# Causal attention scores made twice with 32-row by 64-column tiles, the maxima fed back as a row of the queries

## The diff under test

Queries are taken in chunks of 64. The scores are made twice, from the transposed queries and keys as they stand (no block-diagonal tile), with tiles of 32 rows (one head) by 64 columns, eight to the array. First with queries on partitions, into a four-bank tile `nat`, from which VectorE takes only the maxima. One 32x32-block transpose and sixteen DMAs put the negated maxima into a spare row of the transposed queries, against which the keys hold a one. Then with keys on partitions, in a two-bank tile `t_ps`, where the scores come out less their maxima; one activation takes the exponentials of two heads of each half and writes them where the values' matmuls read them, so that the transposes of the probabilities, the block-diagonal queries and the four value DMAs are gone. The rest of the front works in one bank, `bank7`. The line matmuls of layer A are 128 wide instead of 384, the buffers are four deep, and the pipeline of the two layers has more stages. Not shown: the moves of the same operations to new buffers and semaphores, and the set-up of the masks.

```diff
-UNITS = ((7,), (6,), (5,), (4,), (3, 2), (1, 0))
-NU = len(UNITS)
+QC = 64
+NC = T // QC
+DEPTH = 4
+ONE = DH + 6
...
-        slots = [ctx.enter_context(nc.psum_tensor(f"slot{k}", [P, G, T], F32)) for k in range(2)]
-        bank4, bank5, bank6, bank7 = (ctx.enter_context(nc.psum_tensor(f"bank{k}", [P, 512], F32))
-                                      for k in range(4, 8))
+        nat = ctx.enter_context(nc.psum_tensor("nat", [P, 4, 512], F32))
+        t_ps = ctx.enter_context(nc.psum_tensor("t_ps", [P, 2, 512], F32))
+        bank6, bank7 = (ctx.enter_context(nc.psum_tensor(f"bank{k}", [P, 512], F32)) for k in (6, 7))
+        bank4, bank5 = t_ps[:, 0], t_ps[:, 1]
...
+        def causal_pipeline(eng, step, layer):
+            def on_at(i):
+                return lambda s: 0 <= i - s < NB
+            lo = 2 * DEPTH
+            for i in range(-1, lo):
+                step(i, i % DEPTH, on_at(i))
+            with eng.Fori(lo, NB - 4, DEPTH) as i:
+                for k in range(DEPTH):
+                    step(i + k, k, lambda s: True)
+            for i in range(NB - 4, NB + 6):
+                step(i, i % DEPTH, on_at(i))
+        def key_chunk(jc):
+            return T - QC * jc, 2 * R * (T * jc - QC * jc * (jc - 1) // 2)
...
+            def maxima_in(n, m):
+                sp.wait_ge(S("ntr"), n + 1)
                 carry(sp)
-                if seen(nf - 1):
-                    sp.wait_ge(S("pv"), nf - 1)
+                for r in range(R):
+                    row = W * r + ONE
+                    for j in range(2):
+                        for half in range(2):
+                            rows = QC * j + W * half + r
+                            to = qT[row:row + 1, m, 2 * j:2 * j + 2].rearrange("p k (c h w) -> p (k c) h w", c=NC, h=2)
+                            sp.dma_start(to[:, :, half], negmax_T[rows:rows + W - R + 1:R]).then_inc(S("neg"), 16)
...
-            def values_in(nf, par):
-                sp.wait_ge(S("v_out"), nf + 1)
-                for r in range(R):
-                    rows = slice(W * r, W * r + W)
-                    sp.dma_start(v_blk[rows, par, r], vj[rows]).then_inc(S("v_blk_in"), 16)
...
-            def queries_in(nf, par):
-                sp.wait_ge(S("qT_out"), nf + 1)
-                if seen(nf - 1):
-                    sp.wait_ge(S(f"score{NU - 1}"), nf - 1)
...
+                neg_s, st_s, xr_s = ((3, 5, 2), (2, 5, 2))[layer]
+                if layer == 1 and on(-1):
+                    load(*at_stage(-1))
+                if on(neg_s):
+                    maxima_in(*at_stage(neg_s)[1:])
...
-            def score(u, n, par):
-                if u == 0:
-                    pe.wait_ge(S("q_blk_in"), 64 * (n + 1))
-                    pe.wait_ge(S("kT_out"), n + 1)
-                if seen(n + 1 if u >= 2 else n):
-                    pe.wait_ge(S(f"exp{(u - 2) % NU}"), n + 1 if u >= 2 else n)
-                for j, c in enumerate(UNITS[u]):
-                    ps, keys = scores_of(slots[u % 2][:], u, j), W * (c + 1)
-                    for g0, g1 in ((0, 2), (2, 4)) if len(UNITS[u]) == 1 else ((0, 4),):
-                        mm(ps[:, g0:g1, W * c:keys], ident_bf[:], mask_bf[:, g0:g1],
-                           start=True, stop=False, skip_group_check=True)
-                        for g in range(g0, g1):
-                            last = mm(ps[:, g, 0:keys], q_blk[:, par, g, c].rearrange("p r w -> p (r w)"),
-                                      kT[:, par, g if layer == 0 else 0, 0:keys],
-                                      start=False, stop=True, skip_group_check=True)
-                last.then_inc(S(f"score{u}"), 1)
...
+            def masks(out, mask, rows, r, j, half):
+                mm(out, sel[rows, 32 - 32 * half:96 - 32 * half], mask[rows, half], start=(half == 0), stop=False,
+                   skip_group_check=True, tile_position=(W * r, QC * j))
+            def natural_scores(c, n, m):
+                if c == 0:
+                    pe.wait_ge(S("q_out"), 2 * n + 2)
+                    pe.wait_ge(S("k_out"), 2 * n + 2)
+                if seen(4 * n + c):
+                    pe.wait_ge(S("max"), 4 * n + c)
+                carry(pe)
+                keys = QC * (c + 1)
+                for half in range(2):
+                    for r in range(R):
+                        for j in range(2):
+                            masks(nat[QC * j:QC * j + QC, r, 0:2 * keys].rearrange("p (k s) -> p k s", k=2)[:, :, QC * c:keys],
+                                  nat_mask, slice(W * r, W * r + W), r, j, half)
+                for k in range(2):
+                    for r in range(R):
+                        for j in range(2):
+                            rows, g = slice(W * r, W * r + W), 2 * j + k
+                            last = mm(nat[QC * j:QC * j + QC, r, keys * k:keys * k + keys],
+                                      qT[rows, m, g, QC * c:QC * c + QC], kT[rows, m, g if layer == 0 else 0, 0:keys],
+                                      start=False, stop=True, skip_group_check=True, tile_position=(W * r, QC * j))
+                last.then_inc(S("nat"), 1)
+            def key_scores(jc, rp, n, m):
+                if jc == 0 and rp == 0:
+                    pe.wait_ge(S("neg"), 256 * (n + 1))
+                if seen(8 * n + 2 * jc + rp):
+                    pe.wait_ge(S("e"), 8 * n + 2 * jc + rp)
+                carry(pe)
+                qs = key_chunk(jc)[0]
+                for half in range(2):
+                    for r in (2 * rp, 2 * rp + 1):
+                        for j in range(2):
+                            masks(t_ps[QC * j:QC * j + QC, r % 2, 0:2 * qs].rearrange("p (k s) -> p k s", k=2)[:, :, 0:QC],
+                                  key_mask, slice(W * r, W * r + W), r, j, half)
+                for k in range(2):
+                    for r in (2 * rp, 2 * rp + 1):
+                        for j in range(2):
+                            rows, g = slice(W * r, W * r + W), 2 * j + k
+                            last = mm(t_ps[QC * j:QC * j + QC, r % 2, qs * k:qs * k + qs],
+                                      kT[rows, m, g if layer == 0 else 0, QC * jc:QC * jc + QC], qT[rows, m, g, QC * jc:T],
+                                      start=False, stop=True, skip_group_check=True, tile_position=(W * r, QC * j))
+                last.then_inc(S("t"), 1)
+            def values(jc, n, m):
+                pe.wait_ge(S("e"), 8 * n + 2 * jc + 2)
+                if jc == 0:
+                    pe.wait_ge(S("v_out"), n + 1)
+                    if seen(n):
+                        pe.wait_ge(S("added"), n)
+                qs, p0 = key_chunk(jc)
+                for what in range(2):
+                    for k in range(2):
+                        for r in range(R):
+                            w = ones_blk[:, k] if what else v_blk[:, m, jc, r, k]
+                            at0 = p0 + qs * (2 * r + k)
+                            last = mm(bank6[W * r:W * r + W, T * what + QC * jc:T * what + T], w, pT[:, m % 2, at0:at0 + qs],
+                                      start=(jc == 0 and k == 0 and what == 0), stop=(jc == NC - 1 and k == 1),
+                                      skip_group_check=True, tile_position=(0, W * r))
+                if jc == NC - 1:
                     last.then_inc(S("pv"), 1)
...
+            def line_points(n, m):
+                pe.wait_ge(S("qk_out"), n + 1)
                 for t in range(NT):
+                    last = mm(bank7[:, P * t:P * t + P], xnT[:, m, P * t:P * t + P], w_p[:].rearrange("p a h c -> p (a h c)"),
+                              start=True, stop=True)
+                last.then_inc(S("L_ps"), 1)
+            def values_of(n, m):
+                pe.wait_ge(S("pl"), n + 1)
+                for jc in range(NC):
+                    for j in range(2):
+                        mm(bank7[QC * j:QC * j + QC, QC * jc:QC * jc + QC], xnT[:, m, QC * jc:QC * jc + QC],
+                           w_v[:].rearrange("p (r c) -> p r c", r=R)[:, :, 2 * DH * j:2 * DH * j + 2 * DH],
+                           start=True, stop=True, skip_group_check=True, tile_position=(0, QC * j))
                 for t in range(NT):
+                    last = mm(bank7[:, T + D * t:T + D * t + D], xqT[:, m, P * t:P * t + P], w_int[:],
                               start=True, stop=True, skip_group_check=True)
                 last.then_inc(S("v_ps"), 1)
...
+                if layer == 0:
+                    do(line_points, 1)
+                    do(key_scores, 4, 3, 0)
+                    do(values_of, 1)
+                    do(values, 4, 0)
+                    if on(2):
+                        queries_T(0, base + i - 2, (m - 2) % DEPTH, on(1))
+                    do(key_scores, 4, 3, 1)
+                    do(values, 4, 1)
+                    if on(2):
+                        queries_T(1, base + i - 2, (m - 2) % DEPTH, on(1))
+                    do(key_scores, 3, 0, 0)
```

(217 more changed lines are left out.)

737 lines of the change are left out of this document (308 added, 429 removed).

## The computation

```python
# layer A (first causal layer), x: (32, 256, 128), after a layer norm
qkv = (x @ Wqkv + bqkv).reshape(B, T, 3, H, dh)
std_logits = einsum('bhid,bhjd->bhij', q, k) * dh ** (-0.5)
p1 = (x @ W1p).reshape(B, T, H, 4);  p2 = (x @ W2p).reshape(B, T, H, 4)
lines = p1[..., PI] * p2[..., PJ] - p1[..., PJ] * p2[..., PI]     # 6 per head, then normalised
logits = std_logits + einsum('bhic,bhjc->bhij', lines, lines @ J6.T) * plucker_scale
attn = softmax(where(causal, -inf, logits))
x1 = x + (attn @ v) @ Wout + bout + quantized_linear(x)
# layer B (second causal layer): one latent, many query heads, one key/value head
latent = x @ Wc_down;  q = latent @ Wq_up;  k, v = split(latent @ Wkv_up)
x2 = x1 + (softmax(where(causal, q k / sqrt(8), -inf)) @ v) @ Wc_proj
# then twice: window attention (8 heads of 64, window 64) and a gated FFN
```

## Where the time went without the edit

| what | value |
|---|---|
| time, median of three | 3135.99 us |
| profiled execution, its own time | 3133.97 us |
| its span | 3132.2 us |
| PE / DVE / ACT / POOL busy, whole span | 90% / 71% / 56% / 41% |
| layer A, 20 to 830 us: PE busy, DVE busy, granted clock | 732.54 us, 628.34 us, 0.92 |
| layer A, two token transposes of neighbouring batches start at | 649.85 us and 676.35 us |
| layer B, 1150 to 1350 us: PE busy, DVE busy, granted clock | 192.50 us, 150.79 us, 1.00 |
| layer B, 1100 to 1200 us: batches (reciprocals of 128x256) | 5 |

### Its profile

One profiled execution on the slowest core, in us unless ns is written; L12 is line 12 of the kernel. 1 busy time (PEld: TensorE's weight loads), 2 busy tenths in 40 slices (PEclk: granted clock), 3 DMA queues, 4 the chain that ended last, 5 costly groups with the idle time before them and its releaser, 6 DMA issues.

```text
span 3132.2 us, 90638 instructions
## 1 busy us (share of the span) xinstructions
PE 2833.0 (90%) x33666; PEld 2171.3 (69%) x33666; DVE 2222.3 (71%) x4412; ACT 1749.0 (56%) x4644; POOL 1280.2 (41%) x971
## 2 busy tenths in 40 slices
PE   5999899999879999999879999998897999999799
PEld 4777777777657777777746666665774666666577
DVE  5777777777657777777757777775665777777566
ACT  2444444444435555555457777776335777777633
POOL 4333333333200000000057767764225776776544
PEclk8999999999879999999989999999998999999999
DMA  2111111112122222222121111111232111111133
GB/s 45 36 35 35 36 36 35 35 36 38 30 45 52 50 50 49 52 50 50 34 61 34 38 34 37 35 38 28 76 82 57 34 39 34 37 37 35 29 106 106
DMA packets 485614, 141.52 MB, mean 45 GB/s; under 512 B 351008, under 2 KB 476000, under 8 KB 485536
## 3 DMA queue, kind: packets, MB, share of 16 engines
q1 hardware_dynamic: 468128, 132.08, 19.2%
q10 hardware_dynamic: 17408, 8.39, 0.9%
HBM read 52.04 MB, written 29.36 MB: 26 GB/s over the span
## 4 chain that ended last, share of the span: by engine, by line
PE 60%; DVE 12%; ACT 9%; DMA 8%; issue 6%; SPq 3%; POOL 1%; DVEq 0%; ACTq 0%; POOLq 0%
PE slot L666 13%; PE bank L935 8%; PE bank L685 7%; PE slot L909 5%; ACT wpT L1175 4%; PE slot L895 4%; DMA hs<-h_d 4%; PE slot L923 4%; PE slot L886 4%; DVE inv L1425 3%; ACT probs L1086 3%; DMA q_blk<-qT 3%; DVE pT L1301 2%; PE bank L959 2%; DVE negmax L1289 2%
## 5 line engine op out<-in xcount | busy, mean ns | idle before, releaser
L1086 ACT ACTIVATE probs<-slot,negmax 128x256 f32<-128x256 f32 (+7 forms) x2048 | 597.5, 390 | 648.1 <-DVE negmax L1289 647.9
L666 PE MATMUL slot<-kT,q_blk 128*128 128x256 f32 (+7 forms) x4096 | 715.0, 321 | 0.0
L666 PEld LDWEIGHTS slot<-kT,q_blk 128*128 128x128 f32 x4096 | 582.9, 193 | 35.1 <-issue 2.4
L1289 DVE TENSOR_REDUCE negmax<-slot 128x4 f32<-128x1024 f32 (+7 forms) x512 | 373.2, 749 | 172.8 <-PE slot L666 171.1
L556 POOL TENSOR_TENSOR rot<-rot 128x512 f32<-128x512 f32 x256 | 323.4, 1274 | 346.9 <-DVE rot L1512 339.9
L1301 DVE STREAM_TRANSPOSE pT<-probs 128x1024 f32<-128x1024 f32 (+7 forms) x512 | 379.4, 760 | 21.3 <-ACT probs L1086 21.2
L1169 ACT ACTIVATE wprobs<-slot,wbias,q_rn 128x128 f32<-128x128 f32 x1024 | 371.2, 476 | 4.7 <-DVE wbias L1539 4.7
L935 PE MATMUL bank<-w,hT 128*128 128x512 f32 x512 | 269.0, 630 | 0.9 <-ACT hT L1211 0.9
L1187 ACT ACTIVATE sq<-bank 128x512 f32<-128x512 f32 x256 | 155.5, 609 | 165.7 <-PE bank L935 156.9
L685 PE MATMUL bank<-pT,v_blk 128*32 128x256 f32 (+7 forms) x4096 | 241.3, 311 | 6.1 <-DVE pT L1301 6.1
L1534 DVE TENSOR_REDUCE wnegmax<-slot 128x8 f32<-128x1024 f32 x128 | 155.9, 1218 | 119.6 <-PE slot L886 119.6
(11 more groups left out here) (152 smaller groups left out, 5401.7 us busy)
## 6 DMA issues: line engine op xcount, KB each, us to landing
q_blk<-qT SPq DMA_DIRECT2D x256, 128.0 KB, 3.5
wv<-wv SPq DMA_DIRECT2D x128, 130.0 KB, 2.3
hx<-h_d SPq DMA_DIRECT2D x96, 128.0 KB, 2.4
v_blk<-vj SPq DMA_DIRECT2D x256, 32.0 KB, 1.9
x_d<-res SPq DMA_DIRECT2D x64, 128.0 KB, 1.9
h_d<-hy SPq DMA_DIRECT2D x64, 128.0 KB, 1.8
hs<-h_d SPq DMA_DIRECT2D x96, 64.0 KB
xt<-in_x SPq DMA_DIRECT2D x32, 128.0 KB, 2.1
```

The source lines that it names most:

```text
L666: last = mm(ps[:, g, 0:keys], q_blk[:, par, g, c].rearrange("p r w -> p (r w)"), kT[:, par, g if layer == 0 else 0, 0:keys], start=False, ...
L1086: last = nc.scalar.activation(scores_of(probs[:, u % 2], u, j)[:, g, 0:W * (c + 1)], scores_of(slots[u % 2][:], u, j)[:, g, 0:W * (c + 1)] ...
L1289: last = v.tensor_reduce(negmax[:, c], scores_of(slots[u % 2][:], u, j)[:, :, 0:W * (c + 1)], axis=AX, op=ALU.max, negate=True)
```

## Expected

TensorE bounds both causal layers; waiting for the maxima makes steps about 27 us (B) and 28 to 29 (A): +7 x 32 and +2 x 32, near +290 us with longer fill and drain, a little less possible. Predicted 3,400 us, 3,200 to 3,560.

## Timing with the edit

The edit cost 23.3% of the run time.

The changed kernel takes 3868.49 us (median of four, 3851.66 to 3873.34) against 3134.94 us for the kernel before in the same comparison: a ratio of 1.233, 95% interval 1.2287 to 1.2373. The prediction said slower, 3,400 us with 3,200 to 3,560; the loss is 734 us, nearly three times the 265 us forecast.

A forecast was written before the change was run, and what follows sets the result against it.

The forecast's parts named there:

- the path of the maxima: Between last natural and first key scores: reduction 2.3 us, a transpose, sixteen DMA issues 7 us, landing 1.9 us; about 12 us.
- the rest of a step: TensorE's work in a step outside the maxima's path: 15 us in layer B to 17 us in layer A.
- the price of an issue: Sixteen DMA issues of the maxima on one queue: at least 0.43 us each, 7 us together.
- A longer fill: Pipeline fill and drain get longer; no size of its own, included in the near +290 us.
- TensorE's work: Causal layers by work alone: A falls from some 26.5 to about 24 us a batch, B rises from some 20 to 21.5.
- narrower products: Narrower line and value products on TensorE give back about 2.5 us in layer A, next to nothing in layer B.
- the old scores: Scores of the kernel before on TensorE: about 11.2 us a batch, against an estimated 12.8 us for the new ones.
- the floor of a matmul with 64 columns of weights: Each 64-column weight load on TensorE has a floor of 30 ns, from 32 instructions of 64x64 in 0.97 us.
- The strongest other side: Issues cost 0.1 us, wait vanishes, eight tiles load in parallel, A gains 4 us a batch: about 3,000 us; faster had chance 0.14.

## Afterwards

### Why the direction was right and the size wrong

The kernel became slower because TensorE waits in every step of the two causal layers for sixteen small DMAs that one queue issues one behind the other, and because its clock falls during that wait. With the same DMAs issued into a tile that no matmul reads, and no wait, the kernel took 3099.22 us against 3868.49 us with it: that is 769 us, more than the whole loss of 734 us. With the wait kept but filled with matmuls that compute nothing it took 3627.45 us. So the account against the kernel before (3138.58 us beside these runs) is: 39 us less for the rest of the change, 528 us more for the wait at nearly full clock (3627.45 less 3099.22), 241 us more for the clock (3868.49 less 3627.45); -39 + 528 + 241 is 730 us. The kernel with the wait filled was run once, and the runs of one kernel lie up to some 20 us apart, so the two shares are no better than that; in layer A the filler may also add to the step, which would make the clock's share too low.

The forecast of 3,400 us added the path of the maxima to the rest of a step and came to 27 us for a step of layer B and 28 to 29 us for one of layer A. Two terms of that sum failed: the price of an issue, and the speed of TensorE behind the wait. Measured, the steps of layers B and A were 30.8 and 30.4 us with the wait filled (the longer path alone) and 36.5 and 31.8 us as the kernel stands (the clock as well). A longer fill, which the forecast named without a number, came on top: the first batch of layer A reaches its division 46 us later than before, and from the last division of layer A to the first of layer B it is 22 us longer.

**The path of the maxima (right in kind, sized too short).** The prediction laid it out as a reduction of 2.3 us, sixteen issues of at least 0.43 us and a landing of 1.9 us, about 12 us, against some 6 us of other work in program order. The trace of the changed kernel has the reduction at 2.30 us, the other work at 6.3 us and the landing at 1.68 us. The issues were 0.68 us apart, 11 us and not 7, and the path was 15.5 us. The 0.43 us were read off a load at the start of the kernel; the four DMAs of 32 partitions each in the loop of the kernel before already took 2.49 us, 0.62 each, and that nearer row should have set the price. With four issues (2.71 us) in place of sixteen the kernel took 3125.74 us: the number of issues is what made the wait.

**The clock (the step that was missing).** The sum held 15 to 17 us for the rest of a step, reckoned at the speed of the kernel before, and added the wait to it. But a wait of 7 to 9 us in each step is also idle time, and the profile of the kernel before had a sign of it: granted clock 1.00 in layer B, where TensorE was busy 192.50 of 200 us, 0.92 in layer A, where each step had gaps. In the changed kernel the granted clock was 0.67 in layer B. Behind a wait of 9.18 us the first key scores took 1.95 us; behind 8 us of filler and a wait of 0.88 us they took 1.06. The record of the granted clock shows why layer B pays more than layer A: in layer B the lower clock outlasts the wait by 15 to 25 us in every step, in layer A most of its stretches are about 10 us long in all. What makes that difference is not shown. The Trainium skill, page "TensorE: Matmul & The Clock Gate", section "HAM oscillation — how this bites in real kernels", tells of a loop whose wait for a DMA in every pass makes each following group of matmuls start at the low clock. The trace agrees: projections of 2.07 us behind the wait and 1.13 us ahead of the next one.

**TensorE's work (nearly right in sum, for reasons that were not).** The prediction had 24 us a step for layer A and 21.5 us for layer B by work alone; without the wait they were 22.7 and 22.0 us. Its own terms do not add up to 24: 26.5 us and 1.5 more for the scores and 2.5 less for narrower products is 25.5. It started from 26.5 and 20 us a step, each read at one place, where the averages are 25.6 and 20.9 us; the two errors cancel in its total. It priced the old scores without their mask matmuls (157.6 us busy, up to 2.5 us a batch) and the new ones with theirs. And it took 30 ns as the floor of a matmul with 64 columns of weights, from tiles of 64 rows. With 32 rows the scores of 64 queries and 64 keys went faster, here in the kernel without the wait:

```profile
1428.62 0.57 PE L703 MATMUL nat<-kT,qT 32*64 32x64 f32 x32
1429.12 0.71 PE L750 MATMUL bank<-w_proj,oT 128*128 128x128 f32 x4
```

That is 32 instructions in 0.50 us, 16 ns each, with eight tiles in the array. So doubling the scores was no loss against the kernel before. A kernel that makes them once, with filler of some 2.7 us a step in the places of the others, took 3034.73 us, 64 us less than the 3099.22 us of the one that makes them twice.

**The strongest other side.** The prediction named free issues, with layer A saving 4 us a batch, layer B as before, and 3,000 us in all. When the wait is gone, layer A does save 2.9 us a step (25.6 to 22.7), layer B loses 1.1 (20.9 to 22.0), and the kernel takes 3,099 us; issues were just not free.

**What neither the prediction nor the runs deal with: one step in four.** The loop of the changed kernel holds four steps where that of the kernel before held two. With the wait gone, or with the scores made once, one step in four is longer: in the filled kernel that makes the scores once it is 28.7 us or more in layer B, and 19.0 us the other three. There TensorE stands still for some 4 us ahead of the first matmul of that step, for nothing that the profile shows, as its waits between 150 and 1400 us say (us in total, times, longest):

```profile
PE t_ps L678 <- issue: 15.6, 4, 4.0
PE bank L763 <- issue: 14.9, 4, 4.1
```

The kernel before has no such step. What goes with it is the traffic of the DMA queue that the page calls "instruction", first in the kernel before, then in the changed one (packets, MB, share):

```profile
q8 instruction: 50, 0.82, 0.1%
q8 instruction: 319, 5.23, 0.6%
```

In the kernel before no packet of that kind falls between 115 and 790 us; in the changed kernel they come all through both layers. No run has changed the length of the loop, so the cause is not shown. In the kernel without the wait these steps add some 50 us to the two layers (an estimate from the long steps less the others), more than the 39 us by which it beats the kernel before.

**What an expectation got wrong later.** Leaving the natural scores out altogether was expected to give about 2,750 us and gave 3,200.80. They had been standing where TensorE otherwise waits for the exponentials of a single-buffered PSUM tile. Without them gaps of 0.35, 0.44 and 1.02 us opened, the granted clock fell to 0.77, and 25 matmuls a step that compute nothing, put in the same places, brought the time down by 166 us.

What stays open: whether the kernel with all maxima would keep the 39 us if its sixteen issues were spread over several queues or laid a stage later in the pipeline, and what a loop of two steps would give. None of them was run.

### What to carry to other kernels

Count a path through DMAs by issues, at the price of the nearest row in a loop (here 0.68 us each, though they carry only 1 KB), and lay it against the work that the in-order engine has in between; what does not fit is paid in every step. The Trainium skill, page "Trainium Kernel Development and Optimization", section "Key Constraints", says that issuing from several engines at once saves only the sequencer's issue time; no run here issues them from more than one. Here the issues were 11 of the 15.5 us of the path, so they are what one would want to save. Then price the wait twice, once as idle time and once as matmuls at half the clock, and before taking work off TensorE look at which gap it was filling.

### What the runs showed of the hardware that was not expected

- A DMA of 1 KB in eight runs of 128 bytes keeps the issuing queue for 0.635 us, more than a 128 KB load in the same loop (0.39 us). This row and the next are of SyncE in the changed kernel, first the sixteen issues together with least, median and most ns:

```profile
L313 SPq DMA_DIRECT2D qT<-negmax_T x16: 634/635/682, 520.4 to 530.8; - x16
...
531.85 0.39 SPq L290 DMA_DIRECT2D xt<-in_x  x1
```

- Behind gaps of 0.35, 0.44 and 1.02 us, all within 4.3 us, TensorE ran at 1.2 GHz, in a kernel in which it was busy for 450.49 of 500 us of the layer. With the gaps filled the granted clock there was 0.95 and not 0.77.
- In layer B of the changed kernel the lower clock set in during each wait and lasted 15 to 25 us longer than it; behind the wait of 9.18 us it was 25 us.
- Added work can shorten a kernel: 72 matmuls a step that compute nothing took 241 us off one kernel, 25 a step 166 us off another.
- With eight tiles of 32x64 in the array, 32 f32 instructions that stream 64 columns each took 0.50 us, one every 16 ns; in four tiles of 64x64, with 128 columns, one took 30 ns.
